# Four answer slots, a ScalarE norm and an earlier rounding of weights, in the stage that gathers the experts' answers

**Profiler page.** One profiled execution on the slowest core, in us unless ns is written; L12 is line 12 of the kernel. 1 busy time (PEld: TensorE's weight loads), 2 busy tenths in 40 slices (PEclk: granted clock), 3 DMA queues, 4 the chain that ended last, 5 costly groups with the idle time before them and its releaser, 6 DMA issues. The chain is left out here.

```text
span 1960.4 us, 69664 instructions
## 1 busy us (share of the span) xinstructions
PE 1767.8 (90%) x29661; PEld 1144.6 (58%) x29662; DVE 1201.6 (61%) x2455; ACT 1108.8 (57%) x2012; POOL 1035.6 (53%) x792
## 2 busy tenths in 40 slices
PE   7799978699999912999999999999999999999866
PEld 6566767578888901555555555555555555555444
DVE  6577757445455466566566565665665665656578
ACT  6576644345444323566666666666666666665444
POOL 5333347000000054677777777777777777776511
PEclk9899955799999955999999999999999999999979
DMA  5395022322221132000000000000000000000001
GB/s 178 113 403 204 3 78 89 128 83 102 82 94 69 44 108 63 29 30 3 29 3 30 3 30 26 7 30 3 30 3 30 3 30 3 30 3 3 3 20 47
DMA packets 45607, 111.09 MB, mean 57 GB/s; under 512 B 6606, under 2 KB 23892, under 8 KB 43286
## 3 DMA queue, kind: packets, MB, share of 16 engines
q1 hardware_dynamic: 40596, 94.24, 13.5%
q0 software_dynamic: 4736, 12.85, 1.9%
q10 hardware_dynamic: 4, 0.00, 0.0%
HBM read 58.37 MB, written 48.69 MB: 55 GB/s over the span
## 5 line engine op out<-in xcount | busy, mean ns | idle before, releaser
L1849 PE MATMUL ps_kv<-layer_w_pair,pair 128*128 128x512 f16 x2304 | 545.7, 380 | 0.0
L1779 DVE SCALAR_TENSOR_TENSOR kv<-ps_kv,kv_b 128x512 f32<-128x512 f32 x384 | 265.6, 692 | 379.9 <-PE ps_kv L1849 362.8
L1676 POOL TENSOR_TENSOR kv_pair<-kv,kv_pair 128x1024 f16<-128x1024 f32 x192 | 410.1, 2136 | 135.8 <-ACT kv_pair L1717 135.7
L1849 PEld LDWEIGHTS ps_kv<-layer_w_pair,pair 128*128 128x128 f16 x2304 | 209.3, 97 | 226.8 <-issue 0.5
L1717 ACT ACTIVATE kv_pair<-kv 128x1024 f16<-128x1024 f32 x192 | 201.0, 1047 | 128.4 <-DVE kv L1779 128.4
L1687 POOL TENSOR_TENSOR outer_pair<-outer,outer_pair 128x1024 f16<-128x1024 f32 x96 | 205.0, 2136 | 129.2 <-ACT outer_pair L1747 129.2
L1747 ACT ACTIVATE outer_pair<-outer 128x1024 f16<-128x1024 f32 x96 | 101.5, 1057 | 230.3 <-DVE outer L1798 230.3
L137 PE MATMUL ps_q_or_x<-pair,layer_w_pair 128*128 128x392 f16 x1152 | 213.5, 334 | 7.2 <-PEq L1374 7.2
L137 PE MATMUL ps_q_or_x<-y_pair,layer_w_pair 128*128 128x392 f16 x1152 | 209.8, 332 | 1.2 <-DVE state L1806 1.2
L1414 POOL MEMSET ident_f<- 128x128 f32 x1 | 0.2, 205 | 342.8 <-POOLq L1186 342.8
L137 PEld LDWEIGHTS ps_q_or_x<-pair,layer_w_pair 128*128 128x128 f16 x1152 | 111.1, 96 | 102.5 <-DVE layer_w_pair L1553 7.6
(11 more groups left out here) (271 smaller groups left out, 2924.5 us busy)
## 6 DMA issues: line engine op xcount, KB each, us to landing
queue<-zeros SPq DMA_DIRECT2D x53, 512.0 KB, 5.8
patches<-in_patches_dram SPq DMA_DIRECT2D x25, 384.0 KB, 3.0
layer_w_raw<-in_qkv_w_dram SPq DMA_DIRECT2D x12, 768.0 KB, 4.3
expert_w_raw<-in_in_w_dram SPq DMA_DIRECT2D x8, 1024.0 KB, 4.9
expert_w_raw<-in_out_w_dram SPq DMA_DIRECT2D x8, 1024.0 KB, 7.4
x_tile<-queue SPq DMA_DIRECT2D x28, 256.0 KB, 2.6
answers<-y_tile SPq DMA_DIRECT2D x27, 256.0 KB, 2.1
answers<-zeros SPq DMA_DIRECT2D x8, 512.0 KB, 5.9
```

The source lines that it names most:

```text
L1676: pool.tensor_tensor(kv_pair[:, parity, j, LO], kv[:, j], kv_pair[:, parity, j, HI], ALU.subtract).then_inc(kv_split, 1)
L1779: dve.scalar_tensor_tensor(kv[:, j, p % BATCH, :], ps_kv[:, p % 2, :], 1.0 / WS, kv_b[:, s, :], ALU.mult, ALU.add).then_inc(kv_copied, 1)
L1849: mm = pe.matmul(ps_kv[:, p % 2, :], x, w_qkv[:, b, m, D:3 * D], start=(n == 0), stop=(n == len(terms) - 1))
```

**Starting point.**

| what | value |
|---|---|
| time, median of 3 runs | 1958.32 us (1955.38 to 1960.19) |
| the profiled execution's own time | 1962.21 us |
| its span in the trace | 1960.4 us |
| busy over the span: TensorE, VectorE, ScalarE, GpSimd | 90%, 61%, 57%, 53% |
| first fetch of the stage is issued (L1424) | 692.01 us from the span's start |
| TensorE's first weight load of the layers (L137) | 779.13 us |
| TensorE's weight loads waiting for VectorE's last rounded weights (L1553) | 7.6 us |

**Task.**

```python
h = _L0_tok_ref(x, ...)                                   # patch embedding
h = h + _L0_attn_ref(_layernorm(h), ...)                  # attention over channels
h = h + _L0_ffn_ref(_layernorm(h), ...)                   # 8 experts, each token goes to its best 2
h = h + _L1_attn_ref(_layernorm(h), ...)                  # 12 layers of linear attention
h = h + _L1_ffn_ref(_layernorm(h), ...)

def _layernorm(x, axis=-1, eps=1e-05):
    m = jnp.mean(x, axis=axis, keepdims=True)
    v = jnp.var(x, axis=axis, keepdims=True)
    return (x - m) / jnp.sqrt(v + eps)
```

**Change tried.** The slots for fetched answers go from two to four, and GpSimd waits for the tile four back. VectorE no longer writes the normalised tile: it makes `shift = -mean * rstd` (one value for each row), and ScalarE writes `x2 = rstd * residual + shift`. ScalarE rounds the first layer's weights ahead of its first tile, as soon as they have landed, and VectorE makes one piece's low half behind each of the steps 2 to 9.

```diff
@@ -31,6 +31,7 @@
 MC = HIDDEN // P
 ROWS = 2 * P
 LEAST_TILES = 2
+FETCHED = 4
 V_SLOTS = 3
 SCORE = 1.0 / float(np.sqrt(TOK))
 DEEP, HELD = 3, 4
@@ -1380,16 +1381,18 @@
 
         ident = sb("ident_f", [P, P])
         eps = sb("eps_f", [P, 1])
-        rows_of = sb("answer_rows", [P, 2, TOP, D])
+        rows_of = sb("answer_rows", [P, FETCHED, TOP, D])
         stats = sb("stats_f", [P, 2, 6])
         mean_var = sb("mean_var_f", [P, 2, 2])
         std = sb("std_f", [P, 2])
         rstd = sb("rstd_f", [P, 2])
+        shift = sb("shift_f", [P, 2])
         x2 = sb("x2_tile", [P, 2, D])
         ps_t = ctx.enter_context(nc.psum_tensor("ps_x2_t", [P, 2, 512], F32))
 
         prep_g, passed = sem("f_prep_g"), keep["passed"]
-        gathered = [sem("gathered0"), sem("gathered1")]
+        gathered = [sem(f"gathered{n}") for n in range(FETCHED)]
+        shift_made = sem("f_shift")
         h_steps, std_made, rstd_made, x2_made = sem("f_h_steps"), sem("f_std"), sem("f_rstd"), sem("x2_made")
         turned, state_made = sem("f_turned"), sem("state_made")
         chunk_hi, chunk_split, pads_cleared = sem("f_chunk_hi"), sem("f_chunk_split"), sem("pads_cleared")
@@ -1418,15 +1421,16 @@
             pool.memset(eps[:, :], EPS).then_inc(prep_g, 1)
             for t in range(TILES):
                 rows = min(P, N - t * P)
-                if t >= 2:
-                    pool.wait_ge(h_steps, 4 * t - 6)
+                if t >= FETCHED:
+                    pool.wait_ge(h_steps, 4 * (t - FETCHED) + 2)
                 for k in range(TOP):
-                    pool.indirect_dma_start(rows_of[0:rows, t % 2, k, :], None, answers[0:EXPERT_TILES * ROWS, :],
-                                            bass.IndirectOffsetOnAxis(places[0:rows, k, t:t + 1], 0)).then_inc(gathered[t % 2], 16)
+                    pool.indirect_dma_start(rows_of[0:rows, t % FETCHED, k, :], None, answers[0:EXPERT_TILES * ROWS, :],
+                                            bass.IndirectOffsetOnAxis(places[0:rows, k, t:t + 1], 0)).then_inc(gathered[t % FETCHED], 16)
             ahead.gpsimd(pool)
 
         @block.scalar
         def _(act):
+            ahead.scalar(act)
             act.wait_ge(prep_g, 3)
 
             def root(t, s):
@@ -1445,20 +1449,26 @@
                         out = act.activation(half_of(c, HI, m), chunk_of(c)[:, m], ACT.Copy)
                     out.then_inc(chunk_hi, 1)
 
+            def to_x2(t, s):
+                wait_apart(act, shift_made, t + 1, passed)
+                if t >= 2:
+                    act.wait_ge(turned, t - 1)
+                act.activation(x2[:, s, :], residual[:, t, :], ACT.Identity, bias=shift[:, s:s + 1],
+                               scale=rstd[:, s:s + 1]).then_inc(x2_made, 1)
+
             for t in range(TILES + 4):
-                for lag, stage in ((4, to_hi), (3, keep_state), (0, root)):
+                for lag, stage in ((4, to_hi), (3, keep_state), (1, to_x2), (0, root)):
                     if 0 <= t - lag < TILES:
                         stage(t - lag, (t - lag) % 2)
-            ahead.scalar(act)
 
         @block.vector
         def _(dve):
             def add_answers(t, s):
                 rows = P if not isinstance(t, int) else min(P, N - t * P)
-                dve.wait_ge(gathered[s], 16 * t + 32 - 16 * s)
+                dve.wait_ge(gathered[t % FETCHED], 16 * TOP * (t // FETCHED + 1))
                 h = residual[0:rows, bass.ds(t, 1), :]
                 for k in range(TOP):
-                    dve.scalar_tensor_tensor(h, rows_of[0:rows, s, k:k + 1, :], weights[0:rows, k, bass.ds(t, 1)], h,
+                    dve.scalar_tensor_tensor(h, rows_of[0:rows, t % FETCHED, k:k + 1, :], weights[0:rows, k, bass.ds(t, 1)], h,
                                              ALU.mult, ALU.add).then_inc(h_steps, 1)
                     wait_apart(dve, h_steps, 4 * t + k + 1, passed)
                 dve.bn_stats(stats[:, s, :], residual[:, bass.ds(t, 1), :]).then_inc(h_steps, 1)
@@ -1467,12 +1477,12 @@
 
             def norm(t, s):
                 dve.wait_ge(std_made, t + 1)
+                if t >= 2:
+                    dve.wait_ge(x2_made, t - 1)
                 dve.reciprocal(rstd[:, s:s + 1], std[:, s:s + 1]).then_inc(rstd_made, 1)
                 dve.wait_ge(rstd_made, t + 1)
-                if not isinstance(t, int) or t >= 2:
-                    dve.wait_ge(turned, t - 1)
-                dve.tensor_scalar(x2[:, s:s + 1, :], residual[:, bass.ds(t, 1), :], mean_var[:, s, 0:1], rstd[:, s:s + 1],
-                                  ALU.subtract, ALU.mult).then_inc(x2_made, 1)
+                dve.scalar_tensor_tensor(shift[:, s:s + 1], mean_var[:, s, 0:1], -1.0, rstd[:, s:s + 1],
+                                         ALU.mult, ALU.mult).then_inc(shift_made, 1)
 
             def to_lo(t, s):
                 for c in chunks_ready(t):
@@ -1486,7 +1496,8 @@
                 for lag, stage in ((0, add_answers), (1, norm), (5, to_lo)):
                     if 0 <= t - lag < TILES:
                         stage(t - lag, (t - lag) % 2)
-            ahead.vector(dve)
+                if 2 <= t < 2 + PIECES:
+                    ahead.vector(dve, t - 2)
 
         @block.tensor
         def _(pe):
@@ -1578,9 +1589,8 @@
         for n in range(PIECES):
             piece_hi(act, 0, n)
 
-    def vector(dve):
-        for n in range(PIECES):
-            piece_lo(dve, n + 1, 0, n)
+    def vector(dve, n):
+        piece_lo(dve, n + 1, 0, n)
 
     c.sync, c.gpsimd, c.scalar, c.vector = sync, gpsimd, scalar, vector
     return c
```

**Outcome.** New time over old: 0.9961, so close to no change.

The changed kernel took 1951.91 us in the median of 8 runs (1950.54 to 1955.62), the kernel before 1960.02 us in 8 runs beside them (1954.98 to 1963.15). The ratio is 0.9961, with a 95% interval of 0.9952 to 0.9971: 0.4% faster.

A forecast was written before the change was run, and what follows sets the result against it. VectorE was taken to pace the stage where TensorE waits. Loop 8.5 us (4.1 + 7.8 - 3.4) and tail 4.4 less 0.3 sum to 12.6 us; less about 2.5 for doubts, 1948 us was predicted, range 1943 to 1954.

The forecast's parts named there:

- the slots: Stage between experts and layers: four answer slots should remove the 4.1 us VectorE waits for fetched rows inside the loop.
- the norm: VectorE's loop: the normalising write leaves, 11.1 us in 25 pieces; the shift replacing it costs about 3.3 us; net 7.8 us.
- The early rounding: First layer's weights: low halves add 3.4 us to VectorE's loop, and 4.4 us of tail go at the stage's end.
- the engine that sets the pace: Stage between experts and layers: VectorE sets the pace; GpSimd stands 13.7 us waiting for it to free a slot.
- the longer way through ScalarE: End of the stage: normalising through ScalarE was guessed to give back 0.3 us of the tail saved.
- lump of 2.5 us: Taken off the summed gain: fetch and VectorE still wait for each other, and early rounding may delay ScalarE's first square root.
- The rival: ScalarE reloads tables between square root and normalising: 64 us over 25 tiles, about 1980 us; chance of a slower kernel 0.06.

**Why the prediction was right, and where its terms were off.**

The main cause of the gain is the two further slots. With them alone, put into the kernel before, the stage between the experts and the layers took 81.87 us in place of 87.12 and the kernel 1954.3 us in place of 1959.3 (ratio 0.9976, 0.9966 to 0.9986): 5.25 of the 7.64 us that the whole change takes off the stage. The norm on ScalarE gave another 2.84 us on top of four slots (79.03 us), and nothing with two (87.21 us); put the other way, the slots are worth 8.18 us once the norm has moved. The early rounding of the weights added 0.45 us (79.48 us), which one trace of each can't tell from nothing. In what follows the loop is the stretch from VectorE's first add to its last tile's, and the tail what comes from there to TensorE's first weight load of the layers.

The steps of one tile on VectorE in the timeline before (start us, us, engine, line [idle before]):

```profile
749.93 1.11 DVE L1461 SCALAR_TENSOR_TENSOR residual<-answer_rows,weights,residual 128x256 f32<-128x256 f32 x2
...
752.04 0.41 DVE L1474 TENSOR_SCALAR x_tile<-residual,mean_var_f,rstd_f 128x256 f32<-128x256 f32 x1
...
752.36 1.11 DVE L1461 SCALAR_TENSOR_TENSOR residual<-answer_rows,weights,residual 128x256 f32<-128x256 f32 x2
...
754.47 0.56 DVE L1474 TENSOR_SCALAR x_tile<-residual,mean_var_f,rstd_f 128x256 f32<-128x256 f32 x1
...
755.43 1.12 DVE L1461 SCALAR_TENSOR_TENSOR residual<-answer_rows,weights,residual 128x256 f32<-128x256 f32 x2 [0.40 <-DMA answer_rows<-answers,places]
```

The same in the changed kernel:

```profile
741.13 1.11 DVE L1471 SCALAR_TENSOR_TENSOR residual<-answer_rows,weights,residual 128x256 f32<-128x256 f32 x2
...
743.27 0.16 DVE L1484 SCALAR_TENSOR_TENSOR shift_f<-mean_var_f,rstd_f 128x1 f32<-128x1 f32 x1
743.35 1.15 DVE L1471 SCALAR_TENSOR_TENSOR residual<-answer_rows,weights,residual 128x256 f32<-128x256 f32 x2
```

- The prediction took VectorE for the engine that sets the pace, with two slots costing it 4.1 us of waiting in the loop. The wait was real: with the slots alone the loop got 5.14 us shorter, 1 us more than counted. But VectorE didn't set the pace by itself, and the prediction added up parts that aren't independent. With two slots, taking work off VectorE mostly made it wait longer for fetched rows (11.6 in place of 7.0 us), and the loop got 1.31 us shorter; the rest of what the norm can give came only with four slots.
- The term that was mis-sized most is the norm: 11.1 us of writes leave VectorE, 3.3 us for the shift come, net 7.8 us. With four slots the norm took 4.58 us off the loop (64.73 to 60.15). The 443 ns of a write are its busy time; in the trace of before the next add starts 0.32 us after it (752.04 and 752.36 us), so taking the write away gives back less than was counted. The shift wasn't dear: the next add starts 0.08 us after it (743.27 and 743.35 us). A step without a chunk to split takes 2.22 us now (741.13 to 743.35 us) and took 2.43 us before (749.93 to 752.36 us): 0.21 us a tile, not 0.31, and 24 such steps are 5.0 us. With slots and norm, but the weights rounded behind the tiles, VectorE also waited 0.7 us for fetched rows inside the loop, which bears on the rest.
- For the longer way through ScalarE the prediction guessed 0.3 us of tail. It was 1.28 us (11.41 to 12.69): ScalarE's program order delays the last tile twice. Its square root starts 1.19 us behind its variance (763.84 and 765.03 us), because ScalarE is normalising the tile ahead of it (764.53 us, 0.60 us long); in the kernel before it started 0.04 us behind (769.73 and 769.77 us). Then its normalising queues behind a chunk's split and a copy, and starts 0.78 us after the shift (765.54 and 766.32 us).
- The early rounding was to save 4.4 us of tail for 3.4 us of VectorE's loop. The tail is right, 4.10 us (12.69 to 8.59). The loop paid 4.57 us (60.15 to 64.72). The larger part is what the prediction only named as a doubt, within a lump of 2.5 us: ScalarE's eight pieces and then the table load stood in front of the first square root, and VectorE waited 2.63 us. With the pieces spread one to a step the loop took 61.50 us, so that block of pieces cost 3.2 us. Rounding on VectorE then cost only 1.35 us against the 60.15 us without it, in a loop in which VectorE had already waited 0.7 us for fetched rows.
- The prediction's 12.6 us, less the 2.5 us taken off for doubts, came out as 7.64 us in the stage. The time of 1951.9 us lies inside the range of 1943 to 1954 but above the 1948 us: some 2 us because the gain is smaller, and 1.7 us because the kernel before, in the runs beside it, took 1960.0 us and not the 1958.3 us that the prediction started from. The direction and the terms were foreseen, but not their order: the norm was counted as the largest, at 7.8 us, and the slots as 4.1. That the sum came as close owes something to luck: the slots gave 1.0 us more than counted, the norm 3.2 us less, and the longer way cost 1.0 us more than guessed; and the lump of 2.5 us, which had no row behind it, is about what the first square root cost.
- The rival, a table load at each turn between square root and normalising, did not come about: one load of 1283 ns in the whole stage. The Trainium skill, "ScalarE: Activation LUTs", section "Table sets: the hidden batching unit", says that cheap functions such as copy and identity are in every set; the single load in this trace agrees.

**What to carry to other kernels.**

A wait for a buffer and the work of the engine that frees it are one loop: taking work off that engine gains little while the buffer's round trip (here 5.37 us for two tiles) is as long as the work of the tiles it serves. With two slots the lighter VectorE gained 1.31 us in the loop and lost as much in the tail; with four it gained 4.58. So add buffers first and then lighten the engine. Work moved ahead of a loop is not free just because its engine idles later: what counts is whether the first turn of the loop needs that engine. Here the eight pieces of weights in front of ScalarE's first square root cost the loop 3.2 us, and spreading them one to a turn gave that back. Price an instruction by the start of the next one on its engine, not by its busy time: 0.32 us and not 443 ns for the write that left VectorE.

**What the runs showed of the hardware that was not expected.**

On VectorE an instruction's recorded time can run on into that of the next, where the next doesn't wait for it: the 128x256 write is recorded for 0.41 us (752.04 to 752.45), and the add behind it begins at 752.36 us. An add that waits for its rows has no such early start: it begins at 755.43 us, behind a write recorded until 755.03. An operation of one column is far from 256 times cheaper than one of 256: 162 ns of busy time for the 128x1 shift, against 443 ns for the 128x256 write, and 0.08 against 0.32 us from its start to the next one's. The same 128x1 reciprocal took 131 ns in the mean in both kernels with the write on VectorE and 161 to 163 ns in all four with the norm on ScalarE; why, no run here looked into. ScalarE needs 599 ns for the 128x256 normalising with a scale and a bias from memory, where VectorE took 443 ns and ScalarE's plain copy of 128x256 from PSUM 0.36 us.
